# A layer with eight experts, the first weights as stationary side, by blocks of 256 rows

**Trace summary.** One profiled execution on the slowest core, in us unless ns is written; L12 is line 12 of the kernel. 1 busy time (PEld: TensorE's weight loads), 2 busy tenths in 40 slices (PEclk: granted clock), 3 DMA queues, 4 the chain that ended last, 5 costly groups with the idle time before them and its releaser, 6 DMA issues.

```text
span 1216.4 us, 23239 instructions
## 1 busy us (share of the span) xinstructions
PE 993.0 (82%) x5564; PEld 815.2 (67%) x5565; DVE 712.1 (59%) x1748; ACT 641.0 (53%) x1301; POOL 491.3 (40%) x412
## 2 busy tenths in 40 slices
PE   3875888788878864640499999999999999999996
PEld 1433463535353533430499999999999999999995
DVE  2367978797878779668144445454444444444443
ACT  3486958585868584534144444444444444444442
POOL 0001018182728284587234343343434333333333
PEclk8986868787878786765699999999999999999999
DMA  3000103030303026432132232323223232332322
GB/s 102 14 13 1 39 0 88 4 88 4 91 1 91 10 68 253 139 123 68 36 45 44 42 44 41 46 43 43 43 42 46 41 43 43 42 46 40 45 43 30
DMA packets 73122, 63.47 MB, mean 52 GB/s; under 512 B 24747, under 2 KB 68727, under 8 KB 72439
## 3 DMA queue, kind: packets, MB, share of 16 engines
q0 software_dynamic: 31296, 25.68, 14.6%
q1 hardware_dynamic: 41783, 37.27, 10.4%
HBM read 30.15 MB, written 32.57 MB: 52 GB/s over the span
## 4 chain that ended last, share of the span: by engine, by line
PE 57%; DVE 14%; issue 11%; ACT 9%; POOL 6%; DMA 2%; SPq 1%; POOLq 0%; DVEq 0%; ACTq 0%
PE ps L592 19%; PE ps L616 12%; PE ps L602 7%; PE ps L619 7%; POOL slots L856 5%; ACT mixed_cols L673 2%; DVE st L913 2%; DVE wkv_cols L946 2%; ACT rows_s L673 2%; PE ps L576 2%; DMA slots<-rows_s,posu 1%; PE ps L620 1%; PE ps L578 1%; DVE wkv_cols L953 1%; DVE late_cols L998 1%
## 5 line engine op out<-in xcount | busy, mean ns | idle before, releaser
L893 POOL DMA_INDIRECT out_rows<-yb,ids x132 | 206.0, 1560 | 387.7 <-DMA out_rows<-yb,ids 258.2
L856 POOL DMA_INDIRECT slots<-rows_s,posu x128 | 208.9, 1632 | 132.2 <-issue 131.9
L833 ACT ACTIVATE midt_hi<-ps 128x384 fp32r<-128x384 f32 x264 | 115.3, 489 | 233.2 <-PE ps L602 233.1
L1240 DVE SCALAR_TENSOR_TENSOR yb<-ps,xb,y_lo 128x192 f32<-128x192 f32 x132 | 55.2, 418 | 308.3 <-ACT y_lo L821 281.2
L616 PE MATMUL ps<-w_s,midt_hi 128*128 x792 | 196.0, 356 | 1.5 <-DVE yb L1240 1.5
L1255 DVE TENSOR_TENSOR midt_lo<-ps,midt_hi 128x384 fp32r<-128x384 f32 x264 | 133.7, 548 | 0.4 <-ACT midt_hi L833 0.3
L616 PEld LDWEIGHTS ps<-w_s,midt_hi 128*128 128x128 f32 x792 | 125.4, 189 | 4.8 <-issue 2.6
L619 PEld LDWEIGHTS ps<-w_s,midt_lo 128*128 128x128 f32 x792 | 125.6, 189 | 0.0
L619 PE MATMUL ps<-w_s,midt_lo 128*128 x792 | 125.4, 267 | 0.0
L602 PE MATMUL ps<-ident,mid 128*128 128x128 f32 x792 | 109.1, 274 | 0.0
L886 POOL CAST ids<-xb 128x1 uint32<-128x1 f32 x132 | 100.5, 762 | 5.5 <-DMA xb<-slots 5.5
(11 more groups left out here) (201 smaller groups left out, 2163.7 us busy)
## 6 DMA issues: line engine op xcount, KB each, us to landing
xb<-slots SPq DMA_DIRECT2D x132, 98.0 KB, 1.9
out_rows<-late_cols SPq DMA_DIRECT2D x8, 750.0 KB
w_s<-in_w SPq DMA_DIRECT2D x4, 1152.0 KB, 9.5
late_cols<-in_x SPq DMA_DIRECT2D x9, 390.6 KB
w1b_hl<-in_w1b SPq DMA_DIRECT2D x4, 768.0 KB, 7.2
w1a_lo<-in_w1a SPq DMA_DIRECT2D x4, 768.0 KB, 12.5
out_rows<-yb,ids POOLq DMA_INDIRECT x132, 3.5
slots<-rows_s,posu POOLq DMA_INDIRECT x128, 4.5
```

Of the source, the lines that this page charges most:

```text
L833: act.activation(midt_hi[:, half * FC // 2:(half + 1) * FC // 2, :], ps[:, MT[half], 0:F // 2].rearrange("p (c m) -> p c m", m=128), ACT.C ...
L856: pool.indirect_dma_start(out=slots, out_offset=bass.IndirectOffsetOnAxis(posu[:, k, g:g + 1], 0), in_=xrow[:, k, g, :], in_offset=None, b ...
L893: pool.indirect_dma_start(out=out, out_offset=bass.IndirectOffsetOnAxis(ids[j % 2][:, 0:1], 0), in_=yb[j % 2][:, :], in_offset=None, bound ...
```

**Timings so far.**

| what | value |
|---|---|
| median of 3 runs | 1217.35 us (1217.28 to 1226.74) |
| the profiled execution | 1218.25 us, span 1216.4 us |
| TensorE products busy | 993.0 us (82%) |
| VectorE busy | 712.1 us (59%) |
| ScalarE busy | 641.0 us (53%) |
| GpSimd busy | 491.3 us (40%) |
| TensorE in 560 to 580 us | 0.00 us busy |
| TensorE in 800 to 1000 us | 196.68 us busy of 200, granted clock 1.00 |
| VectorE and ScalarE in 800 to 1000 us | 97.18 and 90.90 us busy of 200 |

**Reference program.**

```python
h = tok(x)
h = h + attn(layernorm(h))
# ffn on z = layernorm(h): E = 8 experts, K = 2, D = 192, F = 768
r = relu(z @ Wr1.T + br1)
score = r @ Wr2.T + br2
_, idx = top_k(score, 2)
w = softmax(where(mask_of(idx), score, -inf))
for e in range(8):
    mid = relu(z @ W1[e].T + b1[e])
    out = out + w[..., e:e+1] * (mid @ W2[e].T + b2[e])
```

**Change tried.** The rows go in 62 blocks of 256 and 8 of 128. W1 is now the stationary side in pieces of 128 columns, and the rows move, so that the products come out with the middle values across the partitions; the separate turning of the middle rows is gone. W1 stays unsplit in SBUF. For each block ScalarE copies the rounded part of its expert's W1 into one of two buffers and VectorE subtracts for the rest, and the biases of the block are loaded from device memory. W2 is split earlier, in the last turn of the first half. The positions for the scatter have two buffers instead of one, and so have the semaphores that wait for it. The token's number is written as an integer from the start, so that GpSimd's conversion per block is gone. The block table takes 37 small steps instead of 16. (The removed W1, turning and W2 products of TensorE stand in the kernel above.)

```diff
-BLOCKS = (2 * TOKENS + E * 127) // 128
+BLOCK = 256
+SINGLES = 8
+MOST = (2 * TOKENS + E * 127) // 128
+DOUBLES = (MOST - SINGLES) // 2
+BLOCKS = DOUBLES + SINGLES
+SPILL = SINGLES // 2
...
-            w1a_lo = sb(ctx, "w1a_lo", [128, E, F], R32)
-            w1b_hl = sb(ctx, "w1b_hl", [128, E, F], R32)
-            xb = [sb(ctx, f"xb{n}", [128, ROWIN]) for n in range(2)]
-            sb(ctx, "gap0", [128, MIXED_COLS - 2 * E * F - 2 * ROWIN])
-
-            w1b_hb = sb(ctx, "w1b_hb", [128, E, F], R32)
-            b2_rows = w1b_hb[:, 0:E * C // F, :].rearrange("p a b -> p (a b)").rearrange("p (e d) -> p e d", d=C)
-            xb += [sb(ctx, f"xb{n}", [128, ROWIN]) for n in range(2, 4)]
-            sb(ctx, "gap1", [128, WKV_COLS - E * F - 2 * ROWIN - E * FC * C])
             w2_s = sb(ctx, "w2_s", [128, 2, E, FC, C], R32)
             w2_lo, w2_hi = w2_s[:, 0, :, :, :], w2_s[:, 1, :, :, :]
-            w1a_hi = sb(ctx, "w1a_hi", [128, E, F], R32)
-            mid = sb(ctx, "mid", [128, F])
-            midt_hi, midt_lo = (sb(ctx, n, [128, FC, 128], R32) for n in ("midt_hi", "midt_lo"))
-            yb = [sb(ctx, f"yb{n}", [128, C]) for n in range(2)]
-            y_lo = sb(ctx, "y_lo", [128, C])
-            x_hi = [sb(ctx, f"x_hi{n}", [128, 256], R32) for n in range(2)]
+            w1b_raw = sb(ctx, "w1b_raw", [128, E, F])
+            w1a_raw = sb(ctx, "w1a_raw", [128, E, F])
+
+            w1_s = [sb(ctx, f"w1_s{n}", [128, 3, F], R32) for n in range(2)]
+            tail_s = [sb(ctx, f"tail_s{n}", [128, F + C], R32) for n in range(2)]
+            midt_hi, midt_lo = (sb(ctx, n, [128, FC, BLOCK], R32) for n in ("midt_hi", "midt_lo"))
+            x_hi = sb(ctx, "x_hi", [128, 2 * BLOCK], R32)
+            xb = [sb(ctx, f"xb{n}", [128, 2, ROWIN]) for n in range(4)]
+            yb = [sb(ctx, f"yb{n}", [128, 2, C]) for n in range(2)]
+            y_lo = sb(ctx, "y_lo", [128, 2, C])
...
-            XT, MID, MT, Y = 0, (1, 2), (3, 4), 5
+            XT, MID, Y = 0, (1, 2, 6), (7, 5)
             UN = 4
-            LONG = 3
-            PASSES = (BLOCKS // UN - 2) // LONG
-            assert BLOCKS % UN == 0
-
-            def each_stretch(eng, stretch):
-
-                stretch(0, UN)
-                with eng.Fori(0, PASSES) as m:
-                    stretch(m * LONG + 1, LONG * UN)
-                stretch(PASSES * LONG + 1, BLOCKS - UN - PASSES * LONG * UN)
+            FIRST_BLOCKS = 6
...
             def each_block(eng, work):
 
-                def stretch(n, count):
-                    for j in range(count):
-                        work(j % UN, n + j // UN)
-
-                each_stretch(eng, stretch)
-
-            def there(i):
-                return not isinstance(i, int) or 0 <= i < BLOCKS
+                for i in range(FIRST_BLOCKS):
+                    work(At(i))
+                with eng.Fori(0, PASSES - 1) as m:
+                    for j in range(UN):
+                        work(At(FIRST_BLOCKS + j, m))
+                for i in range(DOUBLES - UN, BLOCKS):
+                    work(At(i))
+
+            def columns(v, b):
+
+                return v.rearrange("p (c m) -> p c m", m=BLOCK)[:, :, 0:b.halves * 128]
...
                     for e in range(0, E, 2):
-                        sp.dma_start(w1b_hl[:, e:e + 2, :].bitcast(F32), w1b[:, e:e + 2, :]).then_inc(raw_k, 16)
-                    for e in range(0, E, 2):
-                        sp.dma_start(w1a_lo[:, e:e + 2, :].bitcast(F32), w1a[:, e:e + 2, :]).then_inc(raw_k, 16)
+                        sp.dma_start(w2_lo[:, e:e + 2, :, :].bitcast(F32), w2[:, e:e + 2, :, :]).then_inc(w2_raw, 16)
                     store_rows(PAIRS - 2)
 
                     sp.wait_ge(wkv_vec.sem, wkv_vec.all(PAIRS))
-                    for e in range(0, E, 2):
-                        sp.dma_start(w2_lo[:, e:e + 2, :, :].bitcast(F32), w2[:, e:e + 2, :, :]).then_inc(raw_r, 16)
+                    for e in range(0, E, 4):
+                        sp.dma_start(w1b_raw[:, e:e + 4, :], w1b[:, e:e + 4, :]).then_inc(w1_raw, 16)
...
+                    sp.wait_ge(att_pe.sem, att_pe.at("xt2", PAIRS - 1))
+                    for e in range(0, E, 4):
+                        sp.dma_start(w1a_raw[:, e:e + 4, :], w1a[:, e:e + 4, :]).then_inc(w1_raw, 16)
...
+                    def load(b):
+
+                        wait(sp, added, 16 * b.ahead(-4).at_end)
+                        alone(sp)
+                        first = sp.value_load(slot_of[0:1, bass.ds(b.i, 1)], min_val=0, max_val=SPARE)
+                        sp.dma_start(xb[b.j][:, 0:b.halves, 0:ROWLEN],
+                                     slots[bass.ds(first, b.halves * 128), :].rearrange("(h p) c -> p h c", p=128)).then_inc(block_in[b.j], 16)
+
+                    def stage(b):
+
+                        wait(sp, b_y, b.ahead(-2).at_end)
+                        alone(sp)
+                        e = sp.value_load(expert_of[0:1, bass.ds(b.i, 1)], min_val=0, max_val=E - 1)
+                        sp.dma_start(tail_s[b.j % 2][CB:CB + 2, :].bitcast(F32),
+                                     bias_rows[:, bass.ds(e, 1), :].rearrange("n o f -> n (o f)")).then_inc(bias_in[b.j % 2], 16)
...
+                    def up(b):
+
+                        w, t, n = w1_s[b.j % 2], tail_s[b.j % 2], b.halves * 128
+                        pe.wait_ge(w_main_lo, b.i + 1)
+                        pe.wait_ge(w_tail_lo, b.i + 1)
+                        pe.wait_ge(bias_in[b.j % 2], 16 * (b.pair + 1))
+                        pe.wait_ge(e_tail, b.i + 1)
+                        pe.wait_ge(e_lo, b.i + 1)
+                        for c in range(FC):
+                            dst, cols = ps[:, MID[c // 2], c % 2 * BLOCK:c % 2 * BLOCK + n], slice(c * 128, (c + 1) * 128)
+                            pe.matmul(dst, w[:, 0, cols], x_hi[:, 0:n], start=True, stop=False)
+                            pe.matmul(dst, w[:, 1, cols], x_hi[:, 0:n], start=False, stop=False)
+                            pe.matmul(dst, w[:, 0, cols], x_lo[:, 0:n], start=False, stop=False)
+                            pe.matmul(dst, w[:, 2, cols], x_hi[:, BLOCK:BLOCK + n], start=False, stop=False)
+                            mm = pe.matmul(dst, t[0:CB + 2, cols], x_tail[:, 0:n], start=False, stop=True)
+                            if c % 2:
+                                mm.then_inc(b_mid, 1)
+
+                    def down(b, e):
+
+                        wait(pe, e_y, b.at)
+                        for part in (range(4), range(4, FC)):
+                            for half in range(b.halves):
+                                rows = slice(half * 128, (half + 1) * 128)
+                                both, main = ps[:, Y[half], 0:2 * C], ps[:, Y[half], C:2 * C]
+                                for c in part:
+                                    if half == 0 and c % 2 == 0:
+                                        pe.wait_ge(e_thi, 3 * b.i + c // 2 + 1)
+                                        pe.wait_ge(e_tlo, 3 * b.i + c // 2 + 1)
+                                    pe.matmul(both, midt_hi[:, c, rows], w2_s[:, :, bass.ds(e, 1), c, :], start=(c == 0), stop=False)
+                                    pe.matmul(main, midt_lo[:, c, rows], w2_s[:, 1, bass.ds(e, 1), c, :], start=False, stop=False)
+                                if part[-1] == FC - 1:
+                                    pe.matmul(main, pick_b2[:, :], tail_s[b.j % 2][0:CB + 2, F:F + C],
+                                              start=False, stop=True).then_inc(b_y, 1)
+
+                    def work(b):
+                        e = pe.value_load(expert_of[0:1, bass.ds(b.i, 1)], min_val=0, max_val=E - 1)
+                        up(b)
+                        if b.ahead(1).there:
+                            turn_in(b.ahead(1))
+                        down(b, e)
...
-                            act.wait_ge(raw_k, 16 * E)
+                            act.wait_ge(w2_raw, 16 * 4)
                             act.wait_ge(wkv_vec.sem, wkv_vec.all(PAIRS))
-                            for e in (0, E // 2):
-                                act.activation(w1b_hb[:, e:e + E // 2, :], w1b_hl[:, e:e + E // 2, :].bitcast(F32),
-                                               ACT.Copy).then_inc(hi_set, 1)
+                            for n in range(4):
+                                act.activation(w2_hi[:, 2 * n:2 * n + 2, :, :], w2_lo[:, 2 * n:2 * n + 2, :, :].bitcast(F32),
...
-                            wait(act, scattered[0], 16 * G * (o - 1))
+                            wait(act, scattered[par][0], 16 * G * (o // 2))
...
+                    def rows_hi(b):
+                        act.wait_ge(b_xt, b.i + 1)
+                        wait(act, b_mid, 3 * b.i)
+                        act.activation(columns(x_hi[:, :], b), columns(ps[:, XT, :], b), ACT.Copy).then_inc(e_hi, 1)
+                        act.wait_ge(e_hi, b.i + 1)
```

(214 more changed lines are left out.)

260 lines of the change are left out of this document (94 added, 166 removed).

**After the run.** The edit saved 7.4% of the run time.

The kernel after takes 1142.90 us (median of 5 runs, 1126.70 to 1153.67) against 1217.95 us before; the ratio is 0.9264, 95% interval 0.9206 to 0.9322. The forecast was 1132 us in 1105 to 1170. The ratio leaves the two slowest runs out and so is lower than the quotient of the medians. The profiled execution took 1142.90 us, with a span of 1140.7 us. The runs differ in TensorE's mean granted clock: 0.867 in the run of 1128.14 us, 0.838 in that of 1153.67 us.

A forecast was written before the change was run, and what follows sets the result against it. It took TensorE to bound the second half: blocks begin near 581 us, plus 62 x 7.6 = 471, eight single blocks 45, loop turns about 30 and ends 5, giving 1132 us, range 1105 to 1170.

The forecast's parts named there:

- TensorE alone set the pace: In the second half the chain of waits runs through TensorE alone; without the 0.66 us of turnings it still sets the pace.
- Thirty W1 products of 256 columns: W1 products of a double block on TensorE: stream as many columns as twenty of 384, 0.12 us each, 3.6 us.
- The double block: 256 rows on TensorE: 2 x (4.48 - 0.66) = 7.6 us instead of 9.0, with the turning of middle rows gone.
- The new work of ScalarE and VectorE: Per double block 5.6 us ScalarE, 5.8 us VectorE, under 7.6; strongest way to slower: W1 splitting unhidden, 11 us each, near 1340.
- the blocks begin 13 us sooner: End of first half: two position sets and the split moved end the scatters about 14 us sooner; blocks begin near 581, not 594.
- Loop turns: Ends of passes over the blocks: about 30 us in all, as blocks average 0.2 us over the 4.48.
- Eight blocks of 128 rows at the end: The single blocks after the double blocks: near 5.6 us each, 45 us in all.

**Why the prediction was right, and where its steps were wrong.**

**The main cause.** The change lifts two limits of nearly equal length at once. Before, TensorE needed 4.45 to 4.48 us per block of 128 rows, and the adds into the output, each waiting for the landing of the one before, needed 4.50 us (3.54 us to land and 0.95 us to start the next). Without the turning of the middle rows TensorE needs 7.69 us per 256 rows, and the adds go in pairs, so their wait is paid once per 256 rows; a pair takes about 6.3 us, an estimate from 1.85 us between its two issues and the same 3.54 and 0.95 us. One limit alone is worth little: before with four of six turnings left out took 1214.88 us and before with two adds under way 1213.94 us, against some 1221 us, and both together 1194.12 us. Either limit put back in the kernel after takes most of the gain: the double blocks take 479.7 us, with twelve turnings put back in each 561.8 us (the kernel 1206.55 us), with the adds one after another 564.9 us (the kernel 1242.88 us, some 30 us of it in the blocks of 128 rows at the end, mostly from a half clock). Of the 95 us that these rows gained, some 75 are this (62 x (2 x 4.45 - 7.69)); another 18 are the turns of the loop, below.

**The forecast had TensorE alone set the pace: before, a second limit stood right beside it; after, it holds.** It read the chain of waits, which ran through TensorE only. The page before had the other limit in its first group and in its list of transfers:

```profile
L893 POOL DMA_INDIRECT out_rows<-yb,ids x132 | 206.0, 1560 | 387.7 <-DMA out_rows<-yb,ids 258.2
...
out_rows<-yb,ids POOLq DMA_INDIRECT x132, 3.5
```

GpSimd's adds were busy 206.0 us and idle 387.7 us before them, and most of that idle time, 258.2 us, ended with the landing of an add. From issue to landing an add took 3.5 us, the next began 0.95 us later, and the sum is TensorE's 4.48 us within a few hundredths. TensorE was the longer of the two by little: a pass of 12 blocks took 55.3 us, and twelve adds of 4.50 us are 54.0. The forecast still came out because the same change pairs the adds, of which it said nothing: that part is luck. Had the change only removed the turnings, the forecast would have been wrong by some 75 us, by an estimate from the 82 us that they cost in the kernel after and the 6.7 us that four of six were worth alone before.

The Trainium skill, "DMA: Bandwidth & Descriptors", "Rules for kernel authors", says that an accumulating transfer reads its destination and writes it later, and that one has to wait for the earlier transfer's semaphore; by this rule the wait cannot simply be dropped. The kernel after keeps it between blocks, and the trace shows what it costs: 3.5 us to the landing.

**Thirty W1 products of 256 columns take as long as twenty of 384: right.** The estimate was 3.6 us per double block; the timeline has them from 904.71 to 908.33 us, 3.62 us. The double block, estimated at 7.6 us, measured 7.69.

**The new work of ScalarE and VectorE, the splitting of W1 above all, fits beside TensorE: right.** Forecast 5.6 and 5.8 us per double block; their 135.6 and 136.9 us in 200 us are 5.2 and 5.3 us, and TensorE is busy all of the 200 us.

**With a second set of scatter positions, and the splitting of the weights moved away, the blocks begin 13 us sooner: 8.0 us.** The second set of positions brought nothing forward. The forecast took 3.65 us, the length of a transfer, for the wait; before, the last positions waited 2.91 us for the scatter ahead of them. After, nothing waits, but the work that leads to them runs 3.1 us later (scores at 545.38 us against 542.29; why is not shown), and the last scatter starts at 552.47 us instead of 552.26. The other half of the step held: four issues of 2.96 to 4.56 us beside VectorE's subtractions became 1.2 us, and the scatter ends 9.3 us sooner. The Trainium skill, "GPSIMD Engine Reference", "Specifications", says that GpSimd shares its SBUF interfaces with VectorE and contends with its instructions that have two SBUF inputs; the trace agrees, 4.55 us against 1.22 us for one issue of the same scatter while such a subtraction runs. The first load, twice as large, takes 2.60 us instead of 2.00.

**Loop turns, where a pass of the loop over the blocks ends, cost about 30 us: they cost about 1 us.** The 30 us were too much for the kernel before already. There a pass of 12 blocks took 55.3 us where 12 x 4.45 are 53.4, so 1.9 us in each of 10 turns; at one turn the two blocks took 5.80 and 5.05 us. After, the blocks around a turn take at most 0.16 us more than 7.68. This too is gain, some 18 us. It comes from neither of the two limits: with both lifted in the kernel before, the two blocks at a turn still took 5.6 and 5.0 us. What hides the turn after was not isolated.

**Eight blocks of 128 rows at the end, 5.6 us each: 67.9 us instead of 45.** With the loop turns this is the largest miss. At the second of these blocks the biases came 1.35 us late, and TensorE's clock then stayed at half for 48 us (1073.9 to about 1122 us), while it was recorded as busy (10.00 of 10 us in each window from 1080 to 1120 us). With the biases asked for before the rows the wait and the half clock are gone, the eight take 48.2 us and the kernel 1123.51 us. So about 3 of the 23 us are the size of a block and 20 the wait and the clock, in this run; two of the five runs, at 1126.70 and 1128.14 us, can have lost little of it. The misses of the loop turns (29 us too many) and of the single blocks (23 too few) have opposite signs, which is why the sum of 1132 us was close: that is luck too.

**What to carry to other kernels.**

Before pricing what leaves the busiest engine, look for a second closed ring with the same period: an engine that is half idle, with its idle time ended by its own transfer, is as hard a limit as a full one, and removing either limit alone shows little (6.7 us each here, 26.5 together). When a loop's work gets shorter at its end (smaller blocks), check each prefetch against the shorter block: a wait of 1.35 us there cost some 20 us through TensorE's clock. Serial accumulating transfers can be relieved by giving each wait more rows that cannot collide, here the 256 rows of a block, which belong to one expert and so to different tokens.

**What was not expected of the hardware.**

At 1.2 GHz TensorE went on for 48 us with 10.0 of 10 us busy and short products of 0.21 us before the clock rose again, while at the start of the blocks, with products of 256 columns, it rose after 6 us (586.4 to 592.5 us). In the kernel after with its adds one after another the same difference shows: in the double blocks the clock fell five times and was back within 4 us, in the single blocks, after the wait of 4.21 us, it stayed at half to TensorE's last product, 73 us. What keeps it low there stays open. With the biases in time the same single blocks ran at the full clock throughout, with gaps of 0.35 to 0.39 us ahead of seven of them.

A product with 128 moving columns, each with a weight load of its own, takes 0.11 us, one with 256 takes 0.12 us and one with 384 takes 0.176 us, so products of 128 columns are hardly cheaper than those of 256.
